# Unit order of ScalarE, TensorE order in a linear attention tile, and a feed-forward normalisation in pieces of both batches

**Profiler page.** The page is one execution under the profiler, slowest core; times in us unless marked ns, Lnnn a source line. Parts: engine busy times, 40 slices in busy tenths (PEclk is TensorE's granted clock), DMA queues, the critical chain, the costliest instruction groups (busy, mean ns, idle before and its releaser), DMA issues. The chain is left out here.

```text
span 1166.6 us, 32264 instructions
## 1 busy us (share of the span) xinstructions
PE 1049.0 (90%) x12472; PEld 734.3 (63%) x12472; DVE 827.4 (71%) x1458; ACT 824.6 (71%) x2301; POOL 584.4 (50%) x477
## 2 busy tenths in 40 slices
PE   8779999989987999999999986527999999999896
PEld 3367776667753777777776763202677777777674
DVE  3456775657757888888878645693878888888664
ACT  5545554445556889899888776743888988889784
POOL 2633341433466756766666530243866666676450
PEclk9979999999999999999999899768999999999898
DMA  2695343044000110101101000000201001110001
GB/s 76 155 214 169 57 57 56 2 56 57 3 28 19 38 38 19 38 20 41 44 20 38 19 2 19 0 0 28 50 26 32 25 21 47 38 38 20 19 20 37
DMA packets 31309, 49.15 MB, mean 42 GB/s; under 512 B 4196, under 2 KB 19512, under 8 KB 30904
## 3 DMA queue, kind: packets, MB, share of 16 engines
q1 hardware_dynamic: 31160, 47.09, 18.0%
HBM read 22.96 MB, written 7.34 MB: 26 GB/s over the span
## 5 line engine op out<-in xcount | busy, mean ns | idle before, releaser
L1102 PE MATMUL bank<-wqkv,h 128*128 128x512 f32 x384 | 193.4, 619 | 11.1 <-POOL h L1041 6.6
L1962 POOL TENSOR_TENSOR prob<-prob,p_inv 128x1024 f32<-128x1024 f32 x64 | 121.4, 1897 | 131.8 <-DVE p_inv L1697 131.6
L1431 ACT ACTIVATE prob<-bank,neg_max 128x128 f32<-128x128 f32 x512 | 180.7, 376 | 5.7 <-DVE neg_max L1691 4.9
L1949 POOL TENSOR_TENSOR rot_b<-rot_a,rot_b 128x1024 f32<-128x1024 f32 x64 | 151.1, 2361 | 31.1 <-DVE rot_b L1678 31.1
L1955 POOL TENSOR_TENSOR rot_a<-rot_b,qk_scale 128x1024 f32<-128x1024 f32 x64 | 121.9, 1905 | 68.2 <-ACT qk_scale L1421 67.9
L466 POOL TENSOR_TENSOR feat_k<-x_ext 128x504 f32<-128x504 f32 x56 | 65.4, 1169 | 142.2 <-PE bank L766 142.1
L1431 ACT ACTIVATION_READ_ACCUMULATOR prob<-bank,neg_max 128x1 f32 x512 | 110.1, 215 | 0.0
L1677 DVE TENSOR_TENSOR rot_a<-bank,rot 128x512 f32<-128x512 f32 x128 | 87.6, 685 | 25.9 <-ACT qk_sq L1409 24.8
L1102 PEld LDWEIGHTS bank<-wqkv,h 128*128 128x128 f32 x384 | 65.7, 194 | 62.6 <-issue 47.6
L902 DVE SCALAR_TENSOR_TENSOR sq_diag<-sq,square 128x512 f32<-128x512 f32 x64 | 64.2, 1003 | 55.3 <-ACT sq L870 54.7
L854 ACT ACTIVATE f_main<-bank,square 128x512 f32<-128x512 f32 x56 | 38.5, 687 | 88.8 <-PE bank L778 88.8
(11 more groups left out here) (191 smaller groups left out, 2803.0 us busy)
## 6 DMA issues: line engine op xcount, KB each, us to landing
v_mix<-v_nat SPq DMA_DIRECT2D x64, 256.0 KB, 3.7
parts_dram<-part SPq DMA_DIRECT2D x16, 384.0 KB, 5.7
q_stack<-parts_dram SPq DMA_DIRECT2D x48, 128.0 KB, 4.8
k_stack<-parts_dram SPq DMA_DIRECT2D x48, 128.0 KB, 7.7
rot<-in_rot SPq DMA_DIRECT2D x2, 1024.0 KB, 6.8
wqkv<-in_wqkv SPq DMA_DIRECT2D x1, 1536.0 KB, 13.2
w<-in_w SPq DMA_DIRECT2D x4, 341.0 KB, 3.2
x_tok<-in_x SPq DMA_DIRECT2D x4, 256.0 KB, 3.8
```

Of the source, the lines that this page charges most:

```text
L1102: last = pe.matmul(bank[:, :], h[:, par, b, :], wqkv_flat[:, bass.ds(layer1 + k * INNER, INNER)], start=True, stop=True)
L1431: last = act.activation(prob[:, b, hd, :], sim_bank[half][:, hh * P:(hh + 1) * P], ACT.Exp, bias=neg_max[:, b, half, hh:hh + 1], accum_out ...
L1949: pool.tensor_tensor(rot_b[:, b, :], rot_a[:, b, :], rot_b[:, b, :], ALU.add)\
L1962: pool.tensor_tensor(prob[:, b], prob[:, b], p_inv[:, b, :].unsqueeze(2).to_broadcast([P, HEADS, P]), ALU.mult)\
```

**Old kernel.**

- time, median of 3 runs: 1170.55 us (1164.42 to 1173.08)
- the profiled execution: time, span: 1168.4 us, 1166.6 us
- granted clock of TensorE, mean over the span: 0.964
- TensorE busy: 1049.0 us (90%)
- VectorE busy: 827.4 us (71%)
- ScalarE busy: 824.6 us (71%)
- GpSimd busy: 584.4 us (50%)

**Reference program.**

```python
x = x + linear_attention(layernorm(x))      # 16 heads, causal, 2nd-order Taylor features
x = x + ffn(layernorm(x))                   # two layers of local attention and gated FFN
x = x + rwkv(layernorm(x))                  # forward and backward scans
x = x + ffn(layernorm(x))                   # the same weights again

def layernorm(x, eps=1e-5):                 # no gain, no bias
    return (x - mean(x)) / sqrt(var(x) + eps)

def linear_attention(h):                    # x: (2, 1024, 128), f32
    q, k, v = h @ Wq, h @ Wk, h @ Wv        # 16 heads of 16, 16 and 64
    A = tril(taylor_exp(q) @ taylor_exp(k).T)     # features [1, x, x x^T], scaled
    y = (A @ v) / (rows of A summed)
    return y @ Wo

def ffn(x):                                 # for each of 2 layers
    h = shift_token(x)                      # half of the channels come from the token before
    q, k, v = split(h @ wqkv)               # 8 heads of 64
    x = x + local_attention(rotary(l2norm(q)), rotary(l2norm(k)), v) @ wo   # windows of 64
    h = layernorm(shift_token(x)) * g + b
    a, g = split(h @ w1 + b1)
    x = x + (a * gelu(g)) @ w2 + b2
```

**Modification.** Three parts. In the early block ScalarE does `second` of unit 7 before it takes the tokens' projections, and no longer after `first` of unit 8. In a tile of linear attention TensorE does the rest part of the state's update after the main part of the earlier tiles, ahead of the rest part of the earlier tiles; the semaphore `updated` is raised by the last matmul of that rest part, as before. In both feed-forward blocks the normalisation is done in four pieces of 256 columns of each batch (512 columns in all, both batches side by side); the first two pieces are done ahead of the first tile, the other two are put between the steps of the first tile, and GpSimd waits for the piece that a tile reads. The pieces keep their centred columns in the PSUM banks 3 to 6, which hold scores and transposes afterwards, and share bank 7 for the variance.

```diff
--- before.py
+++ after.py
@@ -191,6 +191,54 @@
         def ln_gpsimd(pool, n):
             pool.wait_ge(ln_done, NCH * (n + 1))
 
+
+        PIECE = N // NCH
+        piece_bank, piece_var = [ps[3], ps[4], ps[5], ps[6]], ps[7]
+
+        def piece(buf, i, first):
+            return buf[:, :, first + i * PIECE:first + (i + 1) * PIECE]
+
+        def both(flat):
+            return flat.rearrange("p (b n) -> p b n", b=B)
+
+        def piece_steps(n):
+            base = NCH * n
+
+            def centre_piece(pe, i):
+                if i == 0:
+                    x_ready[n](pe, NCH - 1)
+                pe.matmul(both(piece_bank[i]), centre, piece(xT, i, 0), start=True, stop=True).then_inc(ln_centred, 1)
+
+            def square_piece(act, i):
+                act.wait_ge(ln_centred, base + i + 1)
+                if i >= 2:
+                    act.wait_ge(ln_var, base + i - 1)
+                act.activation(ln_sqr[:, i % 2, :], piece_bank[i], ACT.Square).then_inc(ln_squared, 1)
+
+            def piece_variance(pe, i):
+                pe.wait_ge(ln_squared, base + i + 1)
+                if i >= 1:
+                    pe.wait_ge(ln_logged, base + i)
+                pe.matmul(piece_var, mean, ln_sqr[:, i % 2, :], start=True, stop=True).then_inc(ln_var, 1)
+
+            def invert_piece(act, i):
+                act.wait_ge(ln_var, base + i + 1)
+                if i >= 2:
+                    act.wait_ge(ln_done, base + i - 1)
+                act.activation(ln_inv[:, i % 2, :], piece_var, ACT.Ln, bias=eps_col[:, 0:1]).then_inc(ln_logged, 1)
+                act.wait_ge(ln_logged, base + i + 1)
+                act.activation(ln_inv[:, i % 2, :], ln_inv[:, i % 2, :], ACT.Exp, scale=-0.5).then_inc(ln_scaled, 1)
+
+            def scale_piece(dve, i):
+                dve.wait_ge(ln_scaled, base + i + 1)
+                dve.tensor_tensor(piece(y0, i, 1), both(piece_bank[i]), both(ln_inv[:, i % 2, :]), ALU.mult)\
+                    .then_inc(ln_done, 1)
+
+            def piece_in(eng, i):
+                eng.wait_ge(ln_done, base + i + 1)
+
+            return centre_piece, square_piece, piece_variance, invert_piece, scale_piece, piece_in
+
         def normalise(n, eng):
 
             {nc.tensor: ln_tensor, nc.scalar: ln_scalar, nc.vector: ln_vector, nc.gpsimd: ln_gpsimd}[eng](eng, n)
@@ -310,7 +358,7 @@
         def run_ffn(call, n):
             ffn(nc, t_in, sb, ps, F, call, y0, y_done, ident, centre, mean, identB, eps_col, cols, at_least,
                 wqkv, mask, rot, ld_tab, ld_qkv, tab_done,
-                lambda eng: normalise(n, eng))
+                piece_steps(n))
 
         run_ffn(0, 1)
         rwkv(nc, t_in, sb, sem, bank, ps, xT, y0, cols, r_x,
@@ -606,7 +654,10 @@
                     take_tokens(act, 0, 2, token_at(2))
                     for u in range(3, NQK):
                         first(u)
-                        second(u - 1)
+                        if u != NQK // 2:
+                            second(u - 1)
+                        if u == NQK // 2 - 1:
+                            second(u)
                         for v in tokens_after(u):
                             if v % 2 == 0:
                                 take_tokens(act, 0, v, token_at(v))
@@ -740,6 +791,14 @@
                         for r in range(0, P, HALF):
                             pe.matmul(y_of(h)[r:r + HALF], f_main[:, side, h, r:r + HALF], st[:, h, :],
                                       start=False, stop=False, skip_group_check=True)
+
+                def earlier_rest(n):
+                    s_, j, hg = place(n)
+                    if j == 0:
+                        return
+                    i = queries_with(n)
+                    side = i % 2
+                    st = state[:, (keys_with(n - 1) - 1) % 2]
                     pe.wait_ge(f_rest_out, i)
                     for r in range(0, P, HALF):
                         for p in range(PAIR):
@@ -761,6 +820,12 @@
                             pe.matmul(state_bank[r:r + HALF, h * NV:(h + 1) * NV],
                                       feat_k[:, made % 2, h, r:r + HALF], values[:, j, hg * HG + h, :],
                                       start=(j == 0 and h == 0), stop=(j == NT - 2), skip_group_check=True)
+
+                def update_rest(n):
+                    s_, j, hg = place(n)
+                    if j == NT - 1:
+                        return
+                    made = keys_with(n) - 1
                     for h in range(HG):
                         at = (HG + h % PAIR) * NV
                         last = pe.matmul(state_bank[REST * h:REST * (h + 1), at:at + NV],
@@ -813,6 +878,8 @@
                     update(n)
                     own_tile(n)
                     earlier_tiles(n)
+                    update_rest(n)
+                    earlier_rest(n)
                     turn_features(n + 1)
                     turn_y(n - 1)
                     if n + 2 < ALL:
@@ -963,7 +1030,7 @@
 
 
 def ffn(nc, t_in, sb, ps, S, call, y0, y_done, ident, centre, mean, identB, eps_col, cols, at_least,
-        wqkv, mask, rot, ld_tab, ld_qkv, tab_done, normalise):
+        wqkv, mask, rot, ld_tab, ld_qkv, tab_done, pieces):
 
 
 
@@ -971,6 +1038,7 @@
 
 
     G0 = call * NG
+    centre_piece, square_piece, piece_variance, invert_piece, scale_piece, piece_in = pieces
     with ExitStack() as stack:
         def s(name, shape, dt=F32):
             return sb(f"{name}_{call}", shape, dt, stack)
@@ -1251,15 +1319,22 @@
                     turn_qk(g, 0)
                     attend(g - 1, 0)
 
-                normalise(pe)
+                centre_piece(pe, 0)
+                centre_piece(pe, 1)
+                piece_variance(pe, 0)
+                centre_piece(pe, 2)
+                centre_piece(pe, 3)
+                piece_variance(pe, 1)
                 pe.wait_ge(ld_qkv, 16)
                 pe.wait_ge(ld_tab, 16 * (3 + 2 * DEPTH))
                 pe.wait_ge(S["set_up"], 4 * (call + 1))
-                project(0, 0, (0, 1))
+                project(0, 0)
+                piece_variance(pe, 2)
                 project(0, 1, (0, 1))
-                project(0, 0, (2,))
+                piece_variance(pe, 3)
                 project(0, 1, (2,))
                 project(1, 0, (0,))
+                piece_in(pe, 3)
                 turn_qk(0, 0)
                 project(1, 0, (1,))
                 similar(0, 0)
@@ -1507,10 +1582,18 @@
                     softmax(g - 1, 1, (1,))
                     copy_qk(g, 0)
 
-                normalise(act)
+                act.preload_act_table_set(EXP_SET)
+                square_piece(act, 0)
+                square_piece(act, 1)
+                invert_piece(act, 0)
+                invert_piece(act, 1)
                 square_qk(0, 0)
+                square_piece(act, 2)
+                invert_piece(act, 2)
                 norms(0, 0)
                 square_qk(0, 1)
+                square_piece(act, 3)
+                invert_piece(act, 3)
                 copy_qk(0, 0)
                 square_qk(1, 0)
                 norms(0, 1)
@@ -1772,15 +1855,18 @@
                     give_out(g - 3)
                     rotate(g, 1, 1)
 
-                normalise(dve)
+                scale_piece(dve, 0)
+                scale_piece(dve, 1)
                 dve.wait_ge(S["set_up"], 4 * (call + 1))
                 dve.wait_ge(tab_done, 6 * DEPTH)
                 rotate(0, 0, 0)
                 rotate(0, 0, 1)
                 norms(0, 0)
                 copy_values(0, 0)
+                scale_piece(dve, 2)
                 rotate(0, 1, 0)
                 rotate(0, 1, 1)
+                scale_piece(dve, 3)
                 norms(0, 1)
                 copy_values(0, 1)
                 rotate(1, 0, 0)
@@ -1938,6 +2024,8 @@
 
                 def take_in(g, last=None):
                     par, at1 = g % 2, g % NT * P
+                    if g < NT and g % 2 == 0:
+                        piece_in(pool, g // 2)
                     w(pool, "qkv_done", 2 * g - 2)
                     if last:
                         w(pool, *last)
@@ -1982,7 +2070,6 @@
                 pool.tensor_copy(upper[:, :, 0:WIN], mask[:, NT * WIN:(NT + 1) * WIN].unsqueeze(1)
                              .to_broadcast([P, 2, WIN])).then_inc(S["set_up"], 1)
                 pool.wait_ge(S["set_up"], 4 * (call + 1))
-                normalise(pool)
                 take_in(0)
                 take_in(1, ("h_in", 2))
                 edge(0)
```

**Outcome.** The kernel now needs 1.6% less time.

The changed kernel takes 1151.32 us (median of 4 runs, 1146.71 to 1153.98) against 1169.14 us for the kernel before in the same comparison. The ratio is 0.9842, with a 95% interval of 0.9812 to 0.9871: 1.6% faster.

The account below looks back on a forecast made before the run. No engine was taken to bound the whole; each part acts in a stretch with its own limit. From 1170.55 us, 7 (early block), 6 (feed-forward) and 4 (linear attention) were subtracted, giving about 1153.5 us, range 1140 to 1165.

Parts of the forecast that it names:

- The 6 us: Early block: rounding unit 7 at once lets its parts leave 7.5 us sooner; other engines and the barrier limit this to 6 us.
- the limit passed from the transfers to the block's other work: Early block: the block's other engines, ending near 55.5 us, and the barrier then become the limit.
- The extra for a shorter pause of TensorE: Early block: a little more gain on top of 6 us, because TensorE pauses for less time; 7 in all.
- The term of 7: Early block: whole gain counted, 6 us plus a little for a shorter pause of TensorE.
- 3 us in each of two blocks: Feed-forward: normalising in pieces starts the first tile's chain sooner; 3 us kept in each block, 6 in all.
- The forecast lead of 4.8 us at the first squares: Feed-forward: the chain to the projection's first squares starts about 4.8 us sooner in pieces.
- What is given back: Feed-forward: two pieces return inside the first tile, costing 1.4 us of VectorE, and the transposes wait for piece 3.
- the step that failed: Linear attention: rest update leaves a place where TensorE partly waits for VectorE; ending the masking collision gains each tile more.
- The loss that was forecast: Linear attention: the rest update, 0.35 us for each tile, moves onto the way to the next transposes.
- the forecast of 4: Linear attention: net gain of 4 us, each tile gaining more from the ended collision than the moved rest update costs.

**Why the prediction came out near the measured time, and where its steps missed.**

The prediction was 1153.5 us with a range of 1140 to 1165; measured were 1151.32 us, 17.8 us below the kernel before. **The main cause of the gain is that two starts were moved ahead of work that did not need to stand before them; the larger is the first feed-forward tile, which no longer waits for the normalisation of all tokens: with the pieces alone the kernel took 1161.55 us against 1168.99 (ratio 0.9946, 0.9925 to 0.9968).** The other is the first scores of linear attention: ScalarE's order alone gave a ratio of 0.9959 (0.9934 to 0.9984). The tile order, which starts nothing earlier, gave the least, 0.9974 alone (0.9948 to 0.9999). The three gains add to 14.1 us by their ratios, against 18.5 us by the ratio of the whole (15.1 to 22.0); with intervals of about 2.5 to 3 us on each part the two agree. The sum came close partly by luck: one term was on the high side, and another was met by other steps than those it was counted from.

**Early block: 6 us to the first scores, and 1 more behind them.** The 6 us came: the first scores moved from 61.92 to 55.93 us, and the limit passed from the transfers to the block's other work, as forecast. The extra for a shorter pause of TensorE did not. The pause fell from 9.51 to 3.71 us, but the granted clock was then 0.50 of full speed, the lower of its two levels (1.2 and 2.4 GHz), for the first 8.7 us of linear attention, against 6.5 us before, so TensorE spent more of its start at the lower level and not less. With ScalarE's order alone the whole gained 4.8 us by the ratio (1.9 to 7.7). The term of 7 was 2 us above that, within the interval.

**Feed-forward: 3 us in each of two blocks.** The mechanism held, and the size was a little small: 6.3 us by the ratio with the pieces alone (3.7 to 8.8); in the traces the first softmax comes 2.78 us and 4.06 us sooner in the two blocks of the changed kernel, and 3.80 and 4.05 us with the pieces alone. The forecast lead of 4.8 us at the first squares was 5.73. What the forecast had no term for is TensorE's clock. In the kernel before, TensorE waited for GpSimd's first tile, 3.25 us in one block and 3.34 in the other, and its granted clock was 0.50 just behind each wait. The first projections of the first block:

```profile
355.35 3.56 PE L1102 MATMUL bank<-wqkv,h 128*128 128x512 f32 x4 [3.25 <-POOL h L1041]
```

Four such matmuls take 1.88 us at the full clock. With the pieces alone the clock stayed full in both blocks, so part of this gain is clock. What is given back was named: the two last pieces stand inside the first tile, and the transposes wait for piece 3, since their bank holds its centred columns. With the pieces alone that wait is 0.45 us:

```profile
358.86 1.88 PE L1151 MATMUL bank<-wqkv,h 128*128 128x512 f32 x4
...
360.44 0.69 DVE L234 TENSOR_TENSOR y<-bank,ln_inv 128x512 f32<-128x512 f32 x1 [1.06 <-ACT ln_inv L230]
...
361.19 1.09 PE L1191 MATMUL bank<-square,rot_a 128*128 128x128 f32 x8 [0.45 <-DVE y L234]
```

In the first block of the changed kernel the clock fell once more, behind TensorE's wait for the squares of piece 3:

```profile
350.58 1.35 PE L222 MATMUL bank<-ln_sqr,square 128*128 128x512 f32 x2 [2.22 <-ACT ln_sqr L216]
...
351.73 3.39 PE L1170 MATMUL bank<-wqkv,h 128*128 128x512 f32 x4
...
353.35 0.69 DVE L234 TENSOR_TENSOR y<-bank,ln_inv 128x512 f32<-128x512 f32 x1 [1.28 <-ACT ln_inv L230]
...
354.96 1.04 PE L1210 MATMUL bank<-square,rot_a 128*128 128x128 f32 x8
```

GpSimd had the first tile's q and k scaled at 351.15 us, and piece 3 was scaled at 354.04; the transposes begin at 354.96, behind the slow projections. This block took 23.11 us to its first softmax (clock 0.93), the second 22.13 (clock 1.00), so the fall cost about 1 us, an estimate from these two.

**Linear attention: a net gain, by a reason that carries only part of it.** The prediction held that GpSimd's key features start later, so that VectorE's masking no longer runs beside them, that the rest update lies on TensorE's way as a loss, and that each tile gains more than it loses. The collision did go (1003 ns to 709 ns over the whole of linear attention). The Trainium skill states it in "SBUF — State Buffer", section "Who interferes with whom": a VectorE instruction with two SBUF inputs contends with a GpSimd instruction that reads SBUF. The trace agrees: the masking reads two SBUF tiles, 690 ns where it runs alone and 1.3 us where key features run beside it.

But the step that failed is where the tile waits. These are the steps from one copy of turned features to the next through one undisturbed sequence of 8 tiles, in us:

| kernel | steps | sequence |
|---|---|---|
| before | 4.01, 4.38, 4.39, 3.47, 3.65, 4.39, 6.09 | 30.38 |
| GpSimd later, TensorE as before | 3.79, 4.38, 4.39, 3.47, 3.47, 4.39, 6.10 | 29.99 |
| rest part of the update first, GpSimd as before | 4.02, 4.24, 4.23, 3.55, 3.56, 4.24, 6.09 | 29.93 |
| the change | 3.32, 4.24, 4.23, 3.32, 4.11, 4.23, 6.35 | 29.80 |

In the tiles of 4.38, 4.39 and 3.47 us TensorE goes through its list without a wait, so that neither VectorE's masking nor a place "on the way" matters there: without the collision they stay at 4.38, 4.39 and 3.47 us. They get 0.15 us shorter with a TensorE list in which the rest part (32 columns of the array) no longer stands between two parts of 64 columns. For the tiles of 4.38 and 4.39 us that holds also when nothing else changes: with only the two parts of the update swapped they take 4.23 or 4.24 us, with the masking still at 1003 ns. The tile of 3.47 us then takes 3.55, with a short wait; it needs the later GpSimd too to reach the 3.32 of the change. The Trainium skill says in "TensorEngine Tiling (Array Packing)", section "Key Properties", that changing the tiling mode drains the engine. The traces agree in kind: the same four groups take 1.38 us with the rest part in the middle and 1.23 us with it at the edge. They show the time, not the drain itself.

The loss that was forecast shows in two steps only, 3.65 to 4.11 and 6.09 to 6.35 us. In the first of them a collision has moved rather than gone, as the timeline of the kernel after shows:

```profile
172.89 1.51 POOL L514 TENSOR_TENSOR feat_k<-x_ext 128x504 f32<-128x504 f32 x1 [1.97 <-PE bank L831]
...
173.43 1.09 DVE L514 TENSOR_TENSOR rest_q<-x_ext 128x108 f32<-128x108 f32 x1
...
174.85 0.42 DVE L992 TENSOR_TENSOR y_tok<-bank,z_rec 128x256 f32<-128x256 f32 x1
...
175.42 0.69 PE L775 MATMUL bank<-values,sq_diag 128*64 128x65 f32 x16 [0.56 <-DVE y_tok L992]
```

The rest of the query features takes 1.09 us beside GpSimd instead of 0.26, the normalisation comes that much later, and TensorE waits 0.56 us. In the second TensorE's own part starts as long after the keys as before (1.37 and 1.36 us), and the rest update behind it adds 0.25 us, as the prediction had it, though it had counted 0.35 us for each tile. In sum a sequence is 0.58 us shorter; eight such would give 4.6 us, an estimate, since most sequences of these traces hold other stops. The four steps without a wait give 0.61 us; the first step, where a wait of 0.47 us for VectorE's normalisation is gone, gives 0.69, and the two losses take 0.72. So the net is near the forecast of 4, but it is about what TensorE's shorter list gives, for which the prediction had no term. In the profiled execution linear attention gained only 2.19 us: TensorE's stops inside groups of matmuls (last section) took 7.25 us instead of 6.65, and more of its start ran at the lower clock. The timed gain of the tile order alone is 3.0 us (0.1 to 6.1).

What stays open: the swap of the two parts of the update alone shortened a traced sequence by 0.45 us, but its timed runs show no gain (ratio 0.9992, 0.9971 to 1.0013). How much of the timed gain of the tile order belongs to the shorter list, and how much to the collision, is therefore not settled; the new order with GpSimd started early was not tried.

**What to carry to other kernels.**

Before saying what a reordering costs or gains in a tile, look in the timeline for whether the engine waits in that tile at all: where it goes through its list without a wait, only the length of the list counts, and parts of one array shape are best put side by side. A stage that normalises everything before its first tile can give the first tile away early, but the buffers of the pieces left inside and TensorE's clock then decide how much of the lead is kept (5.73 us became 2.78 in the block in which the clock fell, 5.61 became 4.06 in the other). A transfer that stands behind one unit in another engine's list is worth looking for at every block's end: one moved rounding gave 6 us to the first scores and 4.8 us (1.9 to 7.7) to the whole.

**What the runs showed of the hardware that was not expected.**

TensorE stops inside a group of matmuls that has no wait: 2.71, 1.34 and 2.60 us in the tiles of the kernel before, 1.17, 3.83 and 2.25 us after (stops over 1 us). They fall at other places from kernel to kernel. The page's queue list shows what could be late: one instruction queue brought 102 packets, 1.67 MB, in each run. The Trainium skill ("Runtime: NRT & Kernel Launch", section "Instruction fetch mechanics") says that the sequencer fetches instructions by its own DMA queue in blocks of 16 KiB, mostly hidden; 1.67 MB in 102 packets agrees with the size of a block. The DMA records of the traces tie the stops to these packets. All 26 stops of 0.9 us or more, in the eight kernels traced, end 1.2 to 1.5 us after one of them has landed: the stop of 3.83 us ends at 101.79 us, and its packet ran from 99.07 to 100.32. In the 3 us ahead of such a packet the 16 DMA engines were busy throughout (a mean share of 1.0 or more, as the profile counts the time of packets) in 25 of the 26 cases; ahead of the 262 other packets of that queue in linear attention the median share was 0. So these fetches were not hidden, and all but one landed out of a stretch of full transfers. The loads of the feed-forward tables are not needed for that: with them issued from 182 us on instead of 77, the stop that ended at 126.76 us had its packet land at 125.43, behind the gathers. No run took the bulk transfers away: that they cause the delay is inferred from the timing.

TensorE's clock after a pause: after a pause of 9.51 us TensorE worked 6.5 us at the lower level (0.50) before the clock rose, and after one of 3.71 us 8.7 us. In the first case the clock had fallen about 7 us before the work began, in the second about 1.5 us before it. A shorter pause did not mean less work at the lower clock here.
